# Two value products in one block: attention with every second chunk's value products moved, and a fourth buffer of weights per head

**Trace summary.** One profiled execution on the slowest core, in us unless ns is written; L12 is line 12 of the kernel. 1 busy time (PEld: TensorE's weight loads), 2 busy tenths in 40 slices (PEclk: granted clock), 3 DMA queues, 4 the chain that ended last, 5 costly groups with the idle time before them and its releaser, 6 DMA issues. The chain is left out here.

```text
span 1310.3 us, 19843 instructions
## 1 busy us (share of the span) xinstructions
PE 1037.5 (79%) x5066; PEld 751.5 (57%) x5067; DVE 652.7 (50%) x1262; ACT 523.4 (40%) x971; POOL 459.1 (35%) x387
## 2 busy tenths in 40 slices
PE   6999699999999997267705987999999999997000
PEld 5777455555555553155503865878778778885000
DVE  3333365565656660265694433444344444444677
ACT  2121014545555454133421423565555565553111
POOL 4000101121111212000044776376764676422774
PEclk9999859999999999587956998999999999999555
DMA  8333562665646543634064978577765676532886
GB/s 308 123 115 119 152 139 84 183 157 165 180 144 183 158 134 100 203 101 118 25 264 176 344 274 321 183 248 251 276 218 202 247 269 243 193 112 94 242 293 220
DMA packets 97603, 247.65 MB, mean 189 GB/s; under 512 B 13264, under 2 KB 13776, under 8 KB 93328
## 3 DMA queue, kind: packets, MB, share of 16 engines
q1 hardware_dynamic: 81696, 161.60, 38.8%
q0 software_dynamic: 15856, 85.47, 18.5%
HBM read 144.92 MB, written 101.97 MB: 188 GB/s over the span
## 5 line engine op out<-in xcount | busy, mean ns | idle before, releaser
L1111 POOL TENSOR_TENSOR expert_w_lo<-w_raw,expert_w_hi 128x3072 fp32r<-128x3072 f32 x31 | 211.2, 6814 | 158.5 <-ACT expert_w_hi L1187 158.4
L443 DVE TENSOR_REDUCE mx<-ps_s 128x1 f32<-128x512 f32 (+3 forms) x384 | 196.6, 553 | 123.5 <-PE ps_s L462 94.7
L402 ACT ACTIVATE probs<-ps_st 128x512 f32<-128x512 f32 (+1 forms) x320 | 156.4, 551 | 163.6 <-PE ps_st L482 163.5
L105 PE MATMUL ps_gu<-expert_w_hi,xT_hi 128*128 (+1 forms) x384 | 153.0, 399 | 5.7 <-POOL expert_w_lo L1111 2.2
L375 POOL TENSOR_SCALAR_AFFINE_SELECT probs<-probs 128x256 f32<-128x256 f32 x128 | 51.2, 406 | 299.5 <-ACT probs L402 297.7
L1264 DVE TENSOR_SCALAR gu<-ps_gu 128x512 f32<-128x512 f32 x96 | 66.3, 691 | 176.1 <-PE ps_gu L105 176.1
L462 PE MATMUL ps_s<-ks,qs 96*128 96x512 f32 (+3 forms) x384 | 142.6, 396 | 14.1 <-DVE mx L435 12.9
L105 PE MATMUL ps_gu<-expert_w_hi,xT_lo 128*128 (+1 forms) x384 | 151.7, 395 | 0.0
L105 PE MATMUL ps_gu<-expert_w_lo,xT_hi 128*128 (+1 forms) x384 | 150.8, 393 | 0.0
L503 PE MATMUL ps_o<-probs,vs 128*64 128x512 f32 (+3 forms) x768 | 146.6, 503 | 0.0
L482 PE MATMUL ps_st<-qs,ks 97*128 97x512 f32 (+3 forms) x384 | 137.1, 395 | 1.3 <-ACT probs L402 1.3
(11 more groups left out here) (190 smaller groups left out, 1809.7 us busy)
## 6 DMA issues: line engine op xcount, KB each, us to landing
w_raw<-in_weights_dram POOLq DMA_DIRECT2D x30, 1536.0 KB, 7.0
xs<-zeros SPq DMA_DIRECT2D x32, 784.0 KB
xt<-xs SPq DMA_DIRECT2D x98, 256.0 KB, 2.8
ys<-y SPq DMA_DIRECT2D x96, 256.0 KB, 2.2
qs<-q_hi SPq DMA_DIRECT2D x64, 128.0 KB, 3.2
ks<-k_hi SPq DMA_DIRECT2D x64, 128.0 KB, 3.4
w_raw<-in_weights_dram SPq DMA_DIRECT2D x3, 1536.0 KB, 16.7
ys<-zeros_e POOLq DMA_DIRECT2D x9, 512.0 KB, 7.4
```

What stands on the lines that cost most here:

```text
L105: mm = pe.matmul(out, l, r, start=(first and n == 0), stop=(last and n == len(pairs) - 1))
L402: act.activation(probs[x][k % 3][:, lo:lo + n], ps_st[u % 3][:, 0:n], ACT.Exp).then_inc(exp_done, 1)
L443: dve.tensor_reduce(out, ps_s[n % 3][:, 0:w], AX.X, ALU.max).then_inc(s_taken, 1)
L1111: pool.tensor_tensor(w_lo[:, slot[q]], w_raw[q % RAW][:], f32(w_hi[:, slot[q]]), ALU.subtract).then_inc(w_low, 1)
```

**Old kernel.**

- median of 3 runs: 1311.18 us (1309.2 to 1312.98)
- profiled execution: 1311.88 us, span 1310.3 us
- PE busy in the span: 1037.5 us (79%)
- DVE busy / ACT busy / POOL busy: 652.7 / 523.4 / 459.1 us
- PE busy from 250 to 300 us (attention): 49.85 of 50 us, granted clock 1.00
- DVE and ACT busy from 250 to 300 us: 30.78 and 26.50 us
- `values` matmuls, L503: 146.6 us busy, 768 records, mean 503 ns
- `piece` maxima, L443, DVE: 196.6 us busy, 384, mean 553 ns
- `exp`, L402, ACT: 156.4 us busy, 320, mean 551 ns
- `turn`, L470, PE, whole kernel: 32 times, 9.1 us busy, 2.9 us idle before

**Task.**

```python
# x: (2, 1024, 512) float32, 16 heads of 32
qkv = (x @ w_qkv).reshape(b, s, 3, HEADS, HEAD_DIM)
q, k, v = qkv[:, :, 0], qkv[:, :, 1], qkv[:, :, 2]
scores = jnp.einsum('bqhd,bkhd->bhqk', q / scale, k)
scores = jnp.where(causal_mask, scores, NEG)
attn = softmax(scores, axis=-1)
out = jnp.einsum('bhqk,bkhd->bqhd', attn, v).reshape(b, s, HIDDEN)
x = layernorm(x + out @ w_out)
...  # then 32 experts, top 4 of them, and one shared expert, and a second layernorm
```

**Change tried.** The value products of chunks c-3 and c-2 are done together at the start of each odd iteration, and an even iteration has none. `probs` gets a fourth buffer for each head, and ScalarE's wait for a free buffer looks one chunk further back.

```diff
--- before.py
+++ after.py
@@ -267,7 +267,7 @@
         mx2 = [m_.sb(f"mx2{p}", [P, 8]) for p in range(2)]
         neg_row = [m_.sb(f"neg_row{r}", [KB, P], F32R) for r in range(4)]
         ident = m_.sb("ident_a", [P, P])
-        probs = [[m_.sb(f"probs{x}{r}", [P, 1024]) for r in range(3)] for x in range(2)]
+        probs = [[m_.sb(f"probs{x}{r}", [P, 1024]) for r in range(4)] for x in range(2)]
         o_sb = [[m_.sb(f"o{p}{g}", [P, 512]) for g in range(2)] for p in range(2)]
         zeros = m_.sb("zeros", [P, D])
         ps_st = [m_.ps(f"ps_st{r}", [P, 512]) for r in range(3)]
@@ -371,7 +371,7 @@
                 gap = CHUNKS[k]["diag"]
                 for x in range(2):
                     pool.wait_ge(exp_done, bank_of(NC_ * m + k, len(PARTS[k]) - 1, x) + 1)
-                    at = probs[x][k % 3][:, 0:2 * gap].rearrange("p (a x) -> p a x", a=2)[:, :, 0:P]
+                    at = probs[x][(NC_ * m + k) % 4][:, 0:2 * gap].rearrange("p (a x) -> p a x", a=2)[:, :, 0:P]
                     pool.affine_select(out=at, in_=at, compare_op=ALU.is_ge, fill=0.0, base=0,
                                        pattern=[[0, 2], [1, P]], channel_multiplier=-1).then_inc(masked, 1)
 
@@ -397,9 +397,9 @@
                 units = [CHUNKS[k]["st"][n] for n in PARTS[k][part]]
                 lo, n = units[0][3], units[-1][3] + units[-1][2] - units[0][3]
                 act.wait_ge(st_done, u + 1)
-                if c >= 3:
-                    act.wait_ge(pv_done, c - 2)
-                act.activation(probs[x][k % 3][:, lo:lo + n], ps_st[u % 3][:, 0:n], ACT.Exp).then_inc(exp_done, 1)
+                if c >= 4:
+                    act.wait_ge(pv_done, c - 3)
+                act.activation(probs[x][c % 4][:, lo:lo + n], ps_st[u % 3][:, 0:n], ACT.Exp).then_inc(exp_done, 1)
 
             def output(m, g):
 
@@ -501,7 +501,7 @@
                         pe.wait_ge(masked, 8 * m + 2 * (k - 1))
                 for x in range(2):
                     mm = pe.matmul(ps_o[g][x * W:(x + 1) * W, q0:q0 + w], vs[m % 2][:, kb, x, :],
-                                   probs[x][k % 3][:, col:col + w],
+                                   probs[x][c % 4][:, col:col + w],
                                    start=(kb == 0), stop=(k in (3, 5) and n == 1), skip_group_check=True)
                 if n == 1:
                     mm.then_inc(pv_done, 1)
@@ -515,9 +515,11 @@
             for c in range(LAST + 2):
                 grp = LEAD + c
                 ahead, turning = grp < GROUPS, grp % 3 == 0 and grp <= GROUPS
-                if c >= 2:
-                    values(c - 2, 0)
-                    values(c - 2, 1)
+                if c >= 3 and c % 2 == 1:
+                    for n in range(2):
+                        values(c - 3, n)
+                    for n in range(2):
+                        values(c - 2, n)
                 if turning:
                     turn(grp // 3 - 1)
                 banks = [(part, x) for part in range(len(PARTS[c % NC_])) for x in range(2)] if c < LAST else []
```

**Effect.** Slower: a run takes 1.5% more time than it did.

The change made the kernel slower: 1331.17 us (median of 4 runs, 1327.87 to 1332.63) against 1310.88 us, a ratio of 1.015 (95% interval 1.0124 to 1.0177). The profiled execution took 1327.87 us, 16.0 us more than that of before (1311.88 us).

The account below looks back on a forecast made before the run. TensorE was taken to bound attention, busy all the time at full clock. 1311.2 - 17.5 (switches) + 19.5 (wait) + 2 (end) = 1315 us, with the narrow rings 1316 us; range 1306 to 1325.

Parts of the forecast that it names:

- TensorE bounds attention: In attention TensorE is busy all the time at full clock, while VectorE and ScalarE have 40% to go idle.
- The wait: At transpositions in iterations that are multiples of six: TensorE resumes 1.36 us after the last mask product; fourteen times, 19.5 us lost.
- the empty array: After each of the fourteen waits, the first score product starts on an empty array, 0.1 us.
- The removed switches between full-width and half-width products: In attention, 48 of 96 places where TensorE goes to half-width value products and back vanish: 0.37 us each, 17.5 us saved.
- the 0.1 us for the first score product behind a block: After a value block, 0.34 us until the second score-type product against 0.24 us for the next: 0.1 us per removed switch.
- the entry and the overhead inside a block: Value block: 0.11 us more from the last mask product to the block, 0.16 us too much inside it.
- The end of attention: Last nine iterations: no pieces fill gaps between score products, two sections in a row outrun ScalarE; about 2 us lost.
- the narrow rings: Rings of three banks just suffice elsewhere in attention; they can only add, raising the sum from 1315 to 1316 us.

**Why the prediction was wrong.**

The prediction was 1316 us with a range to 1325; the kernel took 1331.17 us. The direction was right, the size was not.

**The main cause of the loss** is the wait of TensorE for VectorE's maxima. In the iterations that are multiples of six the transposition of the maxima lost the value products that had stood ahead of it, and TensorE now stands idle for 1.1 us, 14 times. With that wait put alone into the kernel before, by moving the transposition ahead of the value products, the kernel took 1330.86 us against 1311.30 us: 19.6 us. In the change the merges give back 13 us of that, and a lower clock behind some of the waits takes another 8 to 11 us. With value products ahead of the transposition again, and two of three merges kept (chunks 4 and 5 of each pair of heads apart), the kernel took 1305.83 us, 5.5 us less than before.

**Step by step.**

- *TensorE bounds attention.* Right: it had been busy 49.85 of 50 us, and the 19.3 us that the wait alone added to its stream came out as 19.6 us in the time.
- *The wait, predicted as 14 times 1.4 us, 19.5 us with the empty array.* Right. The transposition starts 1.34 us after the last mask product, where 1.36 was forecast. The period of six iterations grew from 20.82 to 22.20 us when the wait alone was added, and 14 times 1.38 is 19.3 us.
- *The removed switches between full-width and half-width products, predicted as 48 times 0.37 us, 17.5 us (the product is 17.8).* The mechanism was right, the term too large. In the kernel with chunks 4 and 5 apart, two merges per period saved 0.54 us (20.82 to 20.28 us), so 0.27 each. The third, of chunks 4 and 5, saved 0.31 us: 22.20 us with the wait alone, 21.89 us where the wait came with this merge. One of the 48 was none, as the last two blocks had stood side by side before (16 records from 515.06 us in the timeline of before). So 32 times 0.27 and 15 times 0.31, 13.3 us in all. What was counted too much is the 0.1 us for the first score product behind a block. That product is no faster without the block, since a mask product stands ahead of it instead. The kernel after, timeline:

```profile
307.27 0.23 PE L465 MATMUL ps_s<-mask,ident_b 128*128 128x128 bf16 x1
307.31 0.48 PE L482 MATMUL ps_st<-qs,ks 97*128 97x512 f32 x1
307.63 0.40 PE L462 MATMUL ps_s<-ks,qs 96*128 96x512 f32 x1
307.86 0.40 PE L482 MATMUL ps_st<-qs,ks 97*128 97x512 f32 x1
```

  From the score product behind a mask product to the next are 0.32 us, from that one to the next 0.23 us: the same 0.1 us as behind a value block. The rest of the term, the entry and the overhead inside a block (0.27 us), is just what was saved. The Trainium skill, TensorEngine Tiling (Array Packing), section Key Properties, says that a change of tiling mode drains TensorE. The trace agrees in so far as two value blocks in one need one entry less and are 0.27 us cheaper; the drain itself it doesn't show.
- *The end of attention, predicted as 2 us lost, and 1 us for the narrow rings.* From the last transposition to the last value block there were 21.53 us before (493.53 to 515.06) and 21.63 us after (510.17 to 531.80), with four merges in them. The loss is their 1.1 us and the 0.1 us, so 1.2 us. The rings cost nothing that can be seen: without them the periods add up to a few hundredths of a microsecond (20.82 + 1.38 - 0.54 - 0.31 = 21.35, measured 21.38).
- *The clock was not in the sum at all.* This is the step that failed and that put the time out of the range. The prediction took the wait as idle time at its face value. But in the change TensorE's granted clock fell to 1.2 GHz for 3.4 us behind five to seven of the 14 waits, and each fall made its period 1.62 us longer: 8 to 11 us. With the wait filled by four repeated score products, at the same period of 21.4 us, no fall was left and the kernel took 1321.08 us, 10.1 us less than the change and inside the predicted range. With the smaller saving of the switches and no fall the sum would have been 1318.4 us, inside the range too. The Trainium skill, TensorE: Matmul & The Clock Gate, section Why this matters for your kernels, warns of idle gaps between bursts of matmuls. It speaks of longer gaps than these; here gaps of 1.1 us sufficed in 5 of 14 cases in one trace and 7 of 14 in another, and the measurement decides.

Mended, the sum is -13.3 (switches) + 19.3 (wait) + 1.2 (end) + 8 to 11 (clock) = +15 to +18 us; the medians differ by 20.3 us and the two profiled executions of the change by 16.0 and 19.5 us from that of before. Without the clock it is +7.2 us; the kernel with the wait filled was 9.8 us above the kernel before by medians, and 7.1 us by profiled executions. The 2.7 us between those are not explained.

**What stays open.** The wait alone, in the kernel before, never lowered the clock in its trace, while the wait with only chunks 4 and 5 merged did, six times. In the first, value products follow the wait, in the second score products. That what follows decides is argued, not shown, since the spacing of the waits differs as well (22.20 and 21.89 us), and only some of the waits are followed by a fall. In both traces of the change all twelve falls stand behind the second, fourth and so on of the 14 waits, and none behind the others, though all 14 look alike: so the moment at which a wait comes seems to matter, and no run took it apart from what follows the wait.

**What to carry to other kernels.**

When work is moved on the engine that bounds the kernel, ask of each wait behind its old place what had hidden it: 1.7 us of value products ahead of the transposition were worth more, as cover for VectorE's last reductions (19.3 us in 14 places), than all the switches saved (13.3 us). Merge where no other engine's result is awaited next; the two merges with no wait behind them made this kernel 5.5 us faster, the third turned that into a loss of 20 us. And price idle time on TensorE with the clock that it may cost: read the granted clock in stretches of a few microseconds behind each wait, as a stretch of 3.4 us at half clock shows in a mean over 50 us only as 0.97.

**What the runs showed of the hardware.**

- Waits of 1.1 us of TensorE, one in 21 us, in a stream that is otherwise full, were enough for stretches of 3.4 us at 1.2 GHz, which began 1.7 to 1.9 us after the transposition that ended the wait. They followed 5 of 14 waits in one trace of the change and 7 of 14 in another. In the kernel with only chunks 4 and 5 merged they followed 6 of 14 waits, 0.5 to 2.0 us after the transposition; two of the stretches lasted 6.8 us, and a period with one took 24.9 instead of 21.9 us. With value products right behind the wait (transposition moved, nothing else) the trace has 14 such waits and no stretch at half clock.
- The same waits, filled with repeated products of the same engine, left the granted clock at 1.00 of 2.4 GHz from 202 to 529 us, although nothing useful was done in them.
- A merge of two blocks of half-width products saves 0.27 us for the long blocks of chunks 0 to 3 and 0.31 us for the shorter ones of chunks 4 and 5, so it does not grow with the work in them.
